# Additive attention scores as pairs of 64-row products, with new instruction orders on all engines of a two-layer graph-attention kernel

## The chip, the cores and the metric

One core of one Trainium2 (trn2) chip runs the whole program. The metric is the device time of one execution in microseconds (us), measured on the chip; the kernel before takes 1107.0 us, the median of 3 runs (1106.53 to 1108.12). The engines are called PE (TensorE), DVE (VectorE), ACT (ScalarE), POOL (GpSimd) and SP (SyncE, which here only issues DMAs). Each runs its own list of instructions in order and waits on semaphores for the others.

## What is computed

64 graphs of 128 nodes with 256 features share one adjacency matrix. Two residual layers with layer norm follow each other.

```python
# L0: four-head additive attention, then one head over the 1024 features, then a feed-forward block
Wh = einsum('bnf,hfo->bhno', x, W)
f1 = einsum('bhno,ho->bhn', Wh, a[:, :O]); f2 = einsum('bhno,ho->bhn', Wh, a[:, O:])
e = f1[:, :, :, None] + f2[:, :, None, :]
e = where(e > 0, e, 0.01 * e);  e = where(adj > 0, e, -1e9)
h = elu(einsum('bhnm,bhmo->bhno', softmax(e), Wh))          # 4 heads, concatenated
out = elu(the same with W_out, a_out, one head)
y = relu(out @ w1 + b1) @ w2 + b2 + out
x = layernorm(x + layernorm(y) * gamma + beta)
# L1: dot-product attention with 8 heads of 32, masked by adj
x = layernorm(x + softmax(mask(q k^T / sqrt(32))) v @ Wo.T + bo)
```

## The kernel before, in words

The 64 graphs are worked in 32 groups of two. A group passes through stages that lie some iterations apart (`LAGS`, L61): X loads and splits `x` and makes the additive score parts `f_t`; A is the four-head attention of L0 (`add_scores`, `wh`, softmax, `gat`); B its second attention (`wh2`, `f2`, `add2`, `gat2`); D the feed-forward block, two layer norms and the products `q` and `k`; C the dot-product attention (`qk_scores`, softmax, `v`, `mha`); E the output product `proj` and the last layer norm; O stores. X has lag 0, A 1, B 2, D 3, C 4, E 5, O 6. So one iteration works on six groups at once, one in each stage.

Most products take fp32r operands that are split into a high and a low part (high x high, high x low, low x high), so a product of 256 features is six instructions for one output. ACT makes the high parts, DVE (for `gat` of graph 0: POOL) the low ones. Transposes, `gat`, `gat2`, `qk_scores` and `mha` take plain fp32. `qk_scores` (L471) uses four groups of 32 rows of the array, `mha` (L661) four groups of 32 columns; everything else uses the whole array.

The order of the work is written by hand, once for each engine: the function `body` of PE (L700 to L787), ACT (L1034), POOL (L1259) and DVE (L1574) lists the steps of an iteration, and `iterations` (L324) runs the first 8 unrolled, then a hardware loop of 12 turns of two. After the 32nd, each engine has a hand-written list for the remaining stages of the last five groups (`last[0]` to `last[4]`, PE L790 to L860, DVE L1688 to L1795). `PRODUCTS` (L68) gives each product its PSUM bank (d0 and d1 are two banks wide, b4 to b7 one) and the semaphore of its last reader; a product waits for the last reader of the product that had the bank before it. `LAST_PLACES` (L82) replaces banks near the end.

The steps that the change and the prediction touch:

- `add_scores(hp, g)` (L458): for two of the four heads, two products `f_t` x `pick_r` and two `pick_r` x `f_t`, each 128 rows and 256 columns wide, added up in one bank. `f_t` holds the eight score parts in rows 0 to 7 (high) and 32 to 39 (low, made by `f_low` on DVE, L1540, from 8 rows), and products with the weights' low parts in rows 64 to 71. ACT's `slope` (L874), DVE's `leaky` (L1342) and `add_minus_max` (L1348), ACT's `add_exp` (L893) and DVE's `add_normalise` (L1457) follow, then `probs_transposed` (L557) on PE, `probs_copy` on ACT and `gat_product` (L609).
- `head_score_weights` (L1317): the weights of `f_t`, made once at the start from `pick` rows and head scores.
- POOL's sums of 128x256: `x_beta` (L1212), `h_plus_b2` (L1219) and `x1_plus_bo` (L1247); its wide step `gat_low_0` (L1254); small steps `y_deviation`, `y1_deviation`, `y2_deviation`, `y2_shift`.
- DVE's masked minimum, `add_minus_max` (both operands in SBUF) and `qk_minus_max` (L1362, scores in PSUM, mask in SBUF), one instruction of 128x128 for each head and graph.

```python
def add_scores(hp, g, it):
    pe.wait_ge(*read(f"add_scores_{hp}", it, g))
    ps = at(f"add_scores_{hp}", g)
    by_graph = ps[:, 0:512].rearrange("p (h b m) -> p b h m", h=2, b=G)
    for b in range(G):
        pe.matmul(by_graph[:, b], f_t[:, b, :], pick_r[:, 2 * hp:2 * hp + 2, :],
                  start=(b == 0), stop=False, skip_group_check=True)
    for h in range(2):
        mm = pe.matmul(ps[:, h * G * P:(h + 1) * G * P], pick_r[:, HA + 2 * hp + h, :],
                       f_t[:].rearrange("p b n -> p (b n)"), start=False, stop=True, skip_group_check=True)
```

## Time and profile before

| | |
|---|---|
| median of 3 runs | 1107.0 us (1106.53 to 1108.12) |
| the profiled execution, its own time | 1107.02 us |
| its span in the trace | 1105.2 us |
| granted PE clock over the span | 0.999 of full |
| busy PE / DVE / ACT / POOL | 1072.4 / 972.0 / 879.2 / 361.0 us |

The span runs from the first to the last instruction in the trace; the measured time also holds what lies around it. Busy time counts an engine while an instruction runs on it. PE instructions overlap in the pipe, so the trace gives a matmul a longer duration than its distance to the next one; that distance, from start to start, is what a matmul costs in a full stream. In a timeline equal instructions in a row are merged into one line, with their number behind the x.

### The profile page before, as it was taken

To read this page: it belongs to the slowest core of one execution; us is meant where nothing else is said; L and a number is where in the kernel's file an instruction comes from. 1 tells how busy PE (TensorE), PEld (TensorE's weight loads), DVE (VectorE), ACT (ScalarE), POOL (GpSimd) and SP (SyncE) were. 2 spreads that over 40 slices of the span, in tenths; PEclk is the share of its full clock that TensorE was granted. 3 is DMA by queue.
4 is the path that set the end of the run, shared out by engine and by line. 5 is a ranking of instruction groups with operands and counts; after the bars stand their busy time and mean duration, and the time that the engine had idled before them with its cause. 6 is when DMAs were issued, how large, how long until landed. Compare 5 with 4: busy or idle time off the path is not lost.

```text
span 1105.2 us, 27666 instructions
## 1 busy us (share of the span) xinstructions
PE 1072.4 (97%) x9622; PEld 1003.5 (91%) x9622; DVE 972.0 (88%) x3404; ACT 879.2 (80%) x2736; POOL 361.0 (33%) x494
## 2 busy tenths in 40 slices
PE   8989999999999999999999999999999999999985
PEld 8878999999999999999999999999999999999975
DVE  4578888999998999998899999899999899998897
ACT  5558878878877888887887887887887788888676
POOL 1332333322333322333323233333233332233442
PEclk9999999999999999999999999999999999999999
DMA  8000000010000000000000000000000000000000
GB/s 279 20 20 21 21 30 2 29 30 30 29 28 13 16 28 28 28 28 27 1 28 28 28 28 28 0 28 28 28 28 28 7 21 28 28 19 20 1 21 30
DMA packets 27893, 32.37 MB, mean 29 GB/s; under 512 B 2710, under 2 KB 23450, under 8 KB 27594
## 3 DMA queue, kind: packets, MB, share of 16 engines
q1 hardware_dynamic: 27200, 31.47, 9.2%
q8 instruction: 25, 0.41, 0.2%
q10 hardware_dynamic: 650, 0.34, 0.1%
q14 instruction: 18, 0.15, 0.0%
HBM read 23.41 MB, written 8.39 MB: 29 GB/s over the span
## 4 chain that ended last, share of the span: by engine, by line
PE 91%; DVE 3%; ACT 3%; issue 1%; DMA 0%; POOL 0%; POOLq 0%; DVEq 0%; ACTq 0%
PE b L445 24%; PE d L436 16%; PE b L452 12%; PE d L615 11%; PE d L573 5%; PE b L436 4%; PE b L689 3%; PE d L484 3%; PE b L670 3%; PE b L563 2%; PE b L463 1%; PE b L466 1%; PE b L626 1%; PE b L533 1%; PE b L606 1%
## 5 line engine op out<-in xcount | busy, mean ns | idle before, releaser
L907 ACT ACTIVATE qk_p<-d,qk_max 128x128 f32<-128x128 f32 x480 | 171.3, 436 | 1.1 <-DVE qk_max L1368 1.1
L1222 POOL TENSOR_TENSOR h_res<-h_res,b_r 128x256 f32<-128x256 f32 x64 | 51.6, 826 | 309.9 <-ACT h_res L937 309.9
L907 ACT ACTIVATION_READ_ACCUMULATOR qk_p<-d,qk_max 128x1 f32 x480 | 132.8, 277 | 0.0
L615 PE MATMUL d<-add_pt,wh 128*128 128x128 f32 x1024 | 127.6, 278 | 0.5 <-issue 0.3
L615 PEld LDWEIGHTS d<-add_pt,wh 128*128 128x128 f32 x1024 | 119.1, 192 | 7.0 <-issue 6.3
L445 PE MATMUL b<-wo_w_high,gat_gp_high 128*128 128x258 f32 x504 | 123.8, 283 | 1.0 <-issue 1.0
L445 PE MATMUL b<-wo_w_low,gat_gp_high 128*128 128x258 f32 x504 | 123.8, 283 | 0.0
L1208 POOL TENSOR_TENSOR vare<-mv,eps 128x2 f32<-128x2 f32 x96 | 33.9, 353 | 273.8 <-DVE mv L1339 273.8
L1368 DVE CUSTOM_DVE_ANT_0 d<-d,mask 128x128 f32<-128x128 f32 x480 | 120.8, 326 | 0.3 <-issue 0.3
L1256 POOL TENSOR_TENSOR gat_gp_low<-gat_g,gat_gp_high 128x1024 fp32r<-128x1024 f32 x32 | 76.1, 2378 | 119.5 <-ACT gat_gp_high L997 119.5
L942 ACT ACTIVATE wh<-d 128x1024 f32<-128x1024 f32 x64 | 67.9, 1063 | 52.0 <-PE d L436 51.9
L897 ACT ACTIVATE add_p<-add_p,add_max 128x128 f32<-128x128 f32 x256 | 101.9, 499 | 7.9 <-DVE add_max L1353 7.9
L436 PE MATMUL d<-wh_w_high,x_t_high 128*128 128x512 f32 x256 | 101.8, 398 | 1.6 <-issue 1.6
L436 PE MATMUL d<-wh_w_high,x_t_low 128*128 128x512 f32 x256 | 101.4, 396 | 0.0
L436 PE MATMUL d<-wh_w_low,x_t_high 128*128 128x512 f32 x256 | 101.4, 396 | 0.0
L445 PEld LDWEIGHTS b<-wo_w_high,gat_gp_high 128*128 128x128 f32 x504 | 95.4, 189 | 1.0 <-issue 1.0
L445 PEld LDWEIGHTS b<-wo_w_low,gat_gp_high 128*128 128x128 f32 x504 | 95.2, 189 | 0.0
L1353 DVE CUSTOM_DVE_ANT_0 add_p<-add_p,mask 128x128 f32<-128x128 f32 x256 | 87.8, 403 | 0.0
L1525 DVE SCALAR_TENSOR_TENSOR gat_g<-gat_e,d 128x1024 f32<-128x1024 f32 x64 | 78.0, 1219 | 5.7 <-ACT gat_e L981 4.4
L897 ACT ACTIVATION_READ_ACCUMULATOR add_p<-add_p,add_max 128x1 f32 x256 | 75.9, 297 | 0.0
L1435 DVE TENSOR_TENSOR qk_p<-qk_p,qk_rec 128x1024 f32<-128x1024 f32 x60 | 73.7, 1229 | 1.1
L1210 POOL TENSOR_TENSOR rstd<-vare,power 128x2 f32<-128x2 f32 x96 | 70.3, 732 | 7.5
(249 smaller groups left out, 3532.2 us busy)
## 6 DMA issues: line engine op xcount, KB each, us to landing
x_in<-in_xT SPq DMA_DIRECT2D x32, 256.0 KB, 3.2
x_res<-in_x SPq DMA_DIRECT2D x32, 256.0 KB, 3.2
out_x<-out_s SPq DMA_DIRECT2D x31, 256.0 KB, 2.2
gat_g<-in_W_headsT SPq DMA_DIRECT2D x1, 1024.0 KB, 5.3
wh<-in_W_heads SPq DMA_DIRECT2D x2, 512.0 KB, 8.8
qk_p<-in_W_outT SPq DMA_DIRECT2D x1, 1024.0 KB, 10.4
shared<-in_W_out SPq DMA_DIRECT2D x1, 1024.0 KB, 12.7
qk_pt<-in_w SPq DMA_DIRECT2D x2, 256.0 KB, 9.0
```

Source lines behind the costliest of these rows:

```text
L436: mm = pe.matmul(dst, lhs[a][k], rhs[b][k], start=(k == 0 and i == 0), stop=(k == n - 1 and i == 2))
L445: pe.matmul(dst, *pair, start=(k == 0 and w is weights[0]), stop=False)
L452: mm = pe.matmul(dst, *pair, start=False, stop=(k == n - 1))
L615: mm = pe.matmul(ps[:, k * P:(k + 1) * P], wh[:, b, k * P:(k + 1) * P], add_pt[:, k // KC, b, :], start=True, stop=True)
L897: a = act.activation(t, t, ACT.Exp, bias=add_max[:, j:j + 1], scale=-1.0, accum_out=add_sum[:, j:j + 1])
L907: a = act.activation(qk_p[:, r, ob, b, :], at(f"qk_scores_{half}", g)[:, j * P:(j + 1) * P], ACT.Exp, bias=mx[:, j:j + 1], scale=-1.0, acc ...
L1210: pool.tensor_tensor(rstd[:], vare[:], power[:], ALU.pow).then_inc(rstd_ready, 1)
L1256: pool.tensor_tensor(flat(gat_gp[1][:, 0], "k n"), gat_g[:, 0, :], flat(gat_gp[0][:, 0], "k n").bitcast(F32), ALU.subtract).then_inc(pool_ ...
L1353: d = dve.tensor_tensor_reduce(out=p, in0=p, in1=mask4[:, 0, :], scale=-1.0, scalar=3e38, op0=ALU.add, op1=ALU.min, accum_out=add_max[:, j ...
L1368: d = dve.tensor_tensor_reduce(out=s, in0=s, in1=mask4[:, 0, :], scale=-1.0, scalar=3e38, op0=ALU.add, op1=ALU.min, accum_out=mx[:, j:j + 1])
L1435: dve.tensor_tensor(t, t, rec.unsqueeze(2).broadcast_to([P, 2 * OB * G, P]), ALU.mult)\
L1525: dve.scalar_tensor_tensor(out=gat_g[:, b], in0=gat_e[:, b], scalar=1.0, in1=at(f"gat_{b}", g)[:], op0=ALU.min, op1=ALU.max).then_inc(dve_ ...
```

## The change

`add_scores` does both pairs of heads at once. `f_t` and `pick_r` hold the eight score parts and their low parts in both halves of the 128 rows; heads 0 and 1 use rows 0 to 63, heads 2 and 3 rows 64 to 127, and the eight products alternate between the halves and between two banks. One semaphore says that both are done. `head_score_weights` makes four copies instead of two, `pick` is loaded in six pieces instead of two, and `f_low` becomes one instruction over all 128 rows with a per-row factor (0 or -1, `low_rows`).

The orders of all engines are written anew. The loop covers iterations 8 to 29 (22 of them); iterations 0 to 7 and everything after 29 are lists of single steps (`group[n]`, `last[n]`), in which steps of neighbouring groups are mixed; banks outside the loop come from a longer table, `OTHER_PLACES`. The preparation of the weights is spread over these lists: the low part of the second half of `wh`'s weights moves from POOL to DVE, the first load is split in two. POOL's body takes `x1_plus_bo` before `y2_deviation` instead of behind `y2_shift`, DVE's takes `y2_moments` last, and in the lists some POOL sums wait for a DVE step (`y2_ready`, `y_added`).

```diff
-            def add_scores(hp, g, it):
-                pe.wait_ge(*read(f"add_scores_{hp}", it, g))
-                ps = at(f"add_scores_{hp}", g)
-                by_graph = ps[:, 0:512].rearrange("p (h b m) -> p b h m", h=2, b=G)
+            def add_scores(g, it):
+                for hp in range(2):
+                    pe.wait_ge(*read(f"add_scores_{hp}", it, g))
+                halves = [(hp, at(f"add_scores_{hp}", g), slice(hp * HALF, (hp + 1) * HALF)) for hp in range(2)]
                 for b in range(G):
-                    pe.matmul(by_graph[:, b], f_t[:, b, :], pick_r[:, 2 * hp:2 * hp + 2, :],
-                              start=(b == 0), stop=False, skip_group_check=True)
+                    for hp, ps, rows in halves:
+                        by_graph = ps[:, 0:512].rearrange("p (h b m) -> p b h m", h=2, b=G)
+                        pe.matmul(by_graph[:, b], f_t[rows, b, :], pick_r[rows, 2 * hp:2 * hp + 2, :],
+                                  start=(b == 0), stop=False, skip_group_check=True)
                 for h in range(2):
-                    mm = pe.matmul(ps[:, h * G * P:(h + 1) * G * P], pick_r[:, HA + 2 * hp + h, :],
-                                   f_t[:].rearrange("p b n -> p (b n)"), start=False, stop=True,
-                                   skip_group_check=True)
-                mm.then_inc(pe_done[f"add_scores_done_{hp}"], 1)
+                    for hp, ps, rows in halves:
+                        mm = pe.matmul(ps[:, h * G * P:(h + 1) * G * P], pick_r[rows, HA + 2 * hp + h, :],
+                                       f_t[rows].rearrange("p b n -> p (b n)"), start=False, stop=True,
+                                       skip_group_check=True)
+                mm.then_inc(pe_done["add_scores_done"], 1)
...
             def f_low(g):
                 dve.wait_ge(act_done["f_t_high"], g.plus(1).value())
-                low = flat(f_t[LOW:LOW + 2 * HA], "b n")
-                dve.tensor_tensor(low, at("f_t", g)[LOW:LOW + 2 * HA, 0:G * P], low.bitcast(F32), ALU.subtract)\
-                    .then_inc(dve_done["f_t_low"], 1)
+                rows = flat(f_t[:], "b n")
+                dve.scalar_tensor_tensor(out=rows, in0=rows.bitcast(F32), scalar=low_rows[:, 0:1], in1=at("f_t", g)[:, 0:G * P],
+                                         op0=ALU.mult, op1=ALU.add).then_inc(dve_done["f_t_low"], 1)
...
-            pool.wait_ge(prepared["wh_high"], 2)
-            pool.tensor_tensor(wh_w[1][:, 1], stage_w[:, O1:2 * O1], wh_w[0][:, 1].bitcast(F32), ALU.subtract)\
-                .then_inc(prepared["wh_low_1"], 1)
...
-            act.dma_start(pick_f[0:LOW + 2 * HA], pick).then_inc(prepared["masks_landed"], 16)
-            act.dma_start(pick_f[HALF:HALF + 2 * HA], pick[0:2 * HA]).then_inc(prepared["masks_landed"], 16)
+            for row in (0, 2 * HA, LOW, HALF, HALF + 2 * HA, HALF + LOW):
+                act.dma_start(pick_f[row:row + 2 * HA], pick[0:2 * HA]).then_inc(prepared["masks_landed"], 16)
```

The loop of PE and that of POOL and DVE, after the change (ACT's follows the same pattern; stages in brackets):

```
PE    h_t(D) v(C) qk_scores(C) ffn1(D) add_scores(A) wh2_1(B) wh2_0(B) ffn2(D) wh_0(A) f2_t(B) wh_1(A) qk_probs_t_0(C)
      [wait add_norm(A)] p_t_1(A) p_t_0(A) proj(E) add2_scores(B) qk_probs_t_1(C) gat_0(A) gat_1(A) p2_t(B) x1_t(D)
      mha(C) gat2(B) k(D) q(D) f(X)
POOL  x_beta(D) h_plus_b2(D) y_deviation(D) y1_deviation(D) x1_plus_bo(D) y2_deviation(E) y2_shift(E) gat_low_0(A)
DVE   gat2_low(D) gat_low_1(B) qk_minus_max_1(C) qk_minus_max_0(C) leaky_0(A) leaky_1(A) hid_low(D) add_minus_max_1(A)
      qk normalise_0(C) wh2_values_1(B) y_sum(D) wh2_values_0(B) add_minus_max_0(A) f2_parts(B) y_rows(D) y_moments(D)
      f2_copy(B) qk normalise_1(C) add_normalise(A) y_scale(D) y1_rows(D) y2_sum(E) y1_moments(D) add2_minus_max(B)
      y2_rows(E) add2_normalise(B) x1_rows(D) gat_0(A) x1_low(D) gat_1(A) x_low(X) mha_low(C) gat2(B) gat_high_1(A)
      f_low(X) y2_moments(E)
```

PE's loop before ran: add_scores_0, add_scores_1, qk_scores, proj, ffn1, wh2_0, h_t, ffn2, wh2_1, wh_0, wh_1, p_t_0, p_t_1, qk_probs_t_0, v, f2_t, gat_0, x1_t, add2_scores, qk_probs_t_1, f, q, mha, gat_1, p2_t, k, gat2.

## Rows read from the trace of the kernel before

**Rows 1.** The page: busy time of each engine, and the chain that ended last.
```profile
PE 1072.4 (97%) x9622; PEld 1003.5 (91%) x9622; DVE 972.0 (88%) x3404; ACT 879.2 (80%) x2736; POOL 361.0 (33%) x494
...
PE 91%; DVE 3%; ACT 3%; issue 1%; DMA 0%; POOL 0%; POOLq 0%; DVEq 0%; ACTq 0%
```

**Rows 2.** The chain in order of time (start us, us, what), first and last of 27.
```profile
135.90 5.62 PE d L436 x24
...
990.23 5.62 PE d L436 x24
```

**Rows 3.** Windows: busy time of each engine in the steady stretch, with the columns.
```profile
core 0: us, PE busy (x) PEld busy (x) DVE busy (x) ACT busy (x) POOL busy (x), PEclk, DMA share, GB/s
...
135.90:990.23 854.33, 849.77 (x7723) 798.09 (x7723) 780.75 (x2731) 704.58 (x2212) 282.41 (x390) 1.00 0.08 24
```

**Rows 4.** Windows: the start and the end, same columns.
```profile
20.00:130.00 110.00, 101.62 (x819) 93.65 (x818) 80.42 (x267) 75.36 (x204) 33.17 (x32) 1.00 0.11 33
...
1050.00:1090.00 40.00, 32.97 (x372) 29.43 (x371) 37.76 (x178) 33.66 (x125) 16.22 (x25) 1.00 0.06 22
```

**Rows 5.** Timeline of PE around `add_scores` and `qk_scores`, with the columns.
```profile
start us, us, engine line op out<-in xcount [idle before <-releaser]
...
517.32 0.48 PE L463 MATMUL b<-pick_r,f_t 128*128 128x256 f32 x2
...
518.44 1.17 PE L484 MATMUL d<-k_s,q_s 32*128 32x128 f32 x32
519.54 0.39 PE L445 MATMUL b<-wp_w_high,mha_t_high 128*128 128x256 f32 x1
```

**Rows 6.** Timeline of PE from `p_t` to the first `gat` product.
```profile
535.69 1.03 PE L563 MATMUL b<-ident,add_p 128*128 128x128 f32 x8
536.56 1.04 PE L573 MATMUL d<-ident,qk_p 128*128 128x128 f32 x8
537.35 0.36 PE L436 MATMUL b<-wv_w_high,x_t_high 128*128 128x256 f32 x1
537.55 0.28 PE L436 MATMUL b<-wv_w_low,x_t_high 128*128 128x256 f32 x1
...
538.91 0.38 PE L606 MATMUL b<-ident,f 128*4 128x128 f32 x2
539.13 1.95 PE L615 MATMUL d<-add_pt,wh 128*128 128x128 f32 x16
```

**Rows 7.** Timeline of PE from the last products of `q` to `mha`.
```profile
544.06 0.40 PE L452 MATMUL b<-x_t_low,wq_w_high 128*128 128x256 f32 x2
544.63 1.08 PE L670 MATMUL b<-qk_pt,v_s 128*32 128x128 f32 x32 [0.17 <-issue]
```

**Rows 8.** Timeline of DVE: both normalisations and `f2_copy`.
```profile
533.90 0.20 DVE L1459 RECIPROCAL add_rec<-add_sum 128x8 f32<-128x8 f32 x1
534.14 1.23 DVE L1462 TENSOR_TENSOR add_p<-add_p,add_rec 128x1024 f32<-128x1024 f32 x1
...
538.91 1.22 DVE L1435 TENSOR_TENSOR qk_p<-qk_p,qk_rec 128x1024 f32<-128x1024 f32 x1
...
540.70 0.41 DVE L1499 CAST f_t<-b 4x256 fp32r<-4x256 f32 x1
```

**Rows 9.** Timelines of DVE and POOL: `add_minus_max` and `mha_low` beside POOL's work.
```profile
527.55 0.29 DVE L1353 CUSTOM_DVE_ANT_0 add_p<-add_p,mask 128x128 f32<-128x128 f32 x1
...
527.76 0.82 DVE L1353 CUSTOM_DVE_ANT_0 add_p<-add_p,mask 128x128 f32<-128x128 f32 x1
...
548.00 0.88 DVE L1549 SCALAR_TENSOR_TENSOR mha_t_low<-b,bv_c,mha_t_high 128x256 fp32r<-128x256 f32 x2 [1.33 <-ACT mha_t_high L1015]
...
527.60 1.58 POOL L1222 TENSOR_TENSOR h_res<-h_res,b_r 128x256 f32<-128x256 f32 x2 [10.13 <-ACT h_res L937]
...
546.59 2.37 POOL L1256 TENSOR_TENSOR gat_gp_low<-gat_g,gat_gp_high 128x1024 fp32r<-128x1024 f32 x1 [3.17 <-ACT gat_gp_high L997]
```

**Rows 10.** The chain in order of time at the start: where it waited.
```profile
18.14 1.58 issue
...
38.14 0.99 issue
```

**Rows 11.** Timeline of ACT's queue: the longest of its DMA issues for `pick`.
```profile
3.35 0.72 ACTq L870 DMA_DIRECT2D add_p<-in_pick  x1
```

1740 lines of the change are left out of this document (1242 added, 498 removed), and 74 rows, old and new, of tables (LAST_PLACES, OTHER_PLACES, PRODUCTS).

## The prediction

> **What bounds the kernel now.** I read the page first: TensorE (PE) is busy 97% of the span, VectorE (DVE) 88%, ScalarE (ACT) 80%, and the chain that ended last lies on PE for 91% of it [rows 1]. A busy PE could still be a PE that is held up, so the second view is the chain in order of time: the 24 products of `wh` open a new iteration at 135.90 and, 26 iterations later, at 990.23 [rows 2]. That is 854.33 / 26 = 32.86 us for each, and in the same stretch the table of windows has PE busy 849.77 of 854.33 us, DVE 780.75 and ACT 704.58 [rows 3]. So in the steady part PE is the bound: an iteration costs what PE's products cost plus what switching between them costs, about 0.17 us of an iteration is idle PE, and DVE has some 2.8 us to spare. At both ends this isn't so: between 20 and 130 us PE is idle 8.4 us [rows 4], and between 1050 and 1090 it is DVE that is full (37.76 of 40 us) while PE has 7.0 us idle [rows 4].
>
> **Additive scores.** The eight products of `add_scores` take from 517.32 to 518.44, 1.12 us [rows 5]. A 256-column product follows the last after 0.12 us (`v`: 537.55 to 538.91 for eleven, less the switch at the end) [rows 6], so the eight are 0.96 us and 0.16 us is switching. The change makes eight products of 64 rows, alternately on the lower and the upper half of the array and into two PSUM banks. The trace has no pair of 64-row tiles. The nearest row is `qk_scores`, 32 instructions on four groups of 32 rows in 1.10 us, 0.138 us for four [rows 5]; a plain fp32 instruction of the same 128 columns costs 0.79 / 8 = 0.10 us in a transpose [rows 6]. Four tiles side by side thus cost little more than one. I bound a pair from below by one product (0.12 us) and from above by the quad's 0.14 us: four pairs are 0.48 to 0.56 us, the saving is 0.40 to 0.48, and I take 0.44 us: 32 groups x 0.44 = **14.1 us**. If the pairs don't overlap at all, nothing is saved; that is a rival.
>
> **Switches.** PE pays when it goes from fp32r products to fp32 ones (transposes, `gat`, `qk`) and back: `p_t`, first after `wh`, takes 0.87 us for what `qk_probs_t_0` behind it does in 0.79, and the first product of `v` holds the next up 0.20 us where 0.12 is usual [rows 6]: 0.08 us either way. Going into the column tiles of `mha` is dearer: the last product of `q` begins 0.12 us after 544.06, `mha` at 544.63, 0.33 us more than usual [rows 7]. Leaving `mha` aside, I count 13 changes of kind in an iteration now and 10 in the new loop: 3 x 0.08 = 0.24 us saved. But `add_scores` now stands between `ffn1` and `wh2`, both on the full array, and brings two changes of tile. Their price is between nothing and `mha`'s 0.33 us each; the nearest row is the entry to `qk_scores`, also a split by rows, whose share of the 1.12 us above is no more than 0.08. I take 0.08 each, so 0.24 - 0.16 = 0.08 us is left, x 22 looped iterations = **1.8 us**. The Trainium skill (TensorEngine Tiling (Array Packing), Key Properties) says that changing the tiling mode, not just the tile, drains the engine. By that rule each of the two edges may cost what `mha`'s does, and the sum would come out some 16 us worse; the trace shows such a drain at `mha` and none at `qk_scores`.
>
> **New waits in the loop.** PE's new order is free of waits only if the others keep up, so I went along it with the durations of the old iteration. The narrowest place I found is `probs_transposed` behind `add_norm`. PE issues `f2_t`, `wh_1` (half of the 5.62 us of both) and `qk_probs_t_0` before it: 0.22 + 2.81 + 0.79 = 3.82 us [rows 2, 6]. DVE meanwhile needs `f2_t`'s end (0.38), then `f2_copy` 0.41, the reciprocal and product of `qk` (0.20 + 1.22) and those of `add_normalise` (0.20 + 1.23), 3.64 us in all [rows 6, 8]. Some 0.2 us remain for four semaphores. I put 0 to 0.5 us of wait on an iteration and take 0.1, since elsewhere I found 0.2 us or more: 22 x 0.1 = **2.2 us lost**. Queued behind that wait on PE are `proj`, `add2_scores` and both `gat`, for which ACT and DVE wait in turn. The enlarged `f_low` (128 rows instead of 8) becomes an instruction like `mha_low`'s, 0.44 us (two in 0.88 [rows 9]), no longer than other 256-column ones on DVE. It runs at the end of DVE's iteration, before `qk_scores` may reuse its bank, by my walk with half a microsecond of room: nothing; without that room PE would wait for the rest of its 0.44 us.
>
> **POOL's sums.** While POOL adds `b2` (two sums from 527.60 on, 1.58 us), an `add_minus_max` that reads `add_p` and the mask, both in SBUF, takes 0.82 us, the one before it 0.29; `mha_low`, with one operand in PSUM, isn't stretched while POOL runs `gat_low_0` over it (546.59, 2.37 us) [rows 9]. The new orders put the sums beside `qk_minus_max`, which reads PSUM. Two stretched instructions give DVE back 2 x 0.53 = 1.06 us an iteration. DVE isn't the bound, so in the loop this is worth nothing by itself; it pays for the tighter order.
>
> **The start.** Work that the change leaves as long as it was but issues in another order can win only idle PE. The chain holds 1.58 us before the first `wh` product (there PE waits for POOL's low part of the weights, which moves to DVE) and 0.99 us before the first `wh2` [rows 10]; the idle PE from 20 to 130 us is 8.4 us, the 0.99 included [rows 4], and the 1.58 lies just ahead. Against it stand four more DMA issues on ACT's queue (0.72 us each at most [rows 11], ahead of `x_high` and, once they land, of `pick_copy`; the users of both also wait for the head weights, so nothing, and up to 2 us if that cover is gone), one more on SP's (as much once; the loads behind it land later, hidden by the same wait) and two more small copies on DVE (0.20 us each, as the reciprocal [rows 8], on the path). Bounds: 10 us won, 2.4 lost. I take **6 us**, over half, because most of those gaps have `wh` work of a later group that could fill them, which the new list pulls up.
>
> **The end.** The last 15 us are one chain of latencies that the change keeps. Of the 7.0 us before it, DVE sets the pace [rows 4]; the new list lets the last three groups' DVE work begin within the last PE-bound iterations, which have 2.8 us of DVE room each, and loses stretched sums. Bounds: 0 to 8 us, I take **4 us**.
>
> **Sum.** 14.1 + 1.8 - 2.2 + 6 + 4 = 23.7 us off the span of 1105.2: 1081.5. The profiled execution took 1107.02 us, 1.8 more than its span and equal to the median, 1107.0: 1083 us.
>
> **Rivals.**
> (1) *The tile changes drain.* Each of the two edges costs 0.33 rather than 0.08 us: 32 x 0.5 = 16 us worse, 1099. For it: `mha`; against: `qk_scores`. Chance 0.11. The drain rule named above is this case.
> (2) *The pairs run one after another*, so the change does not do what it says: 14 us back, 1097. For it: four tiles already cost 0.138 us and not 0.10, so something serialises; against: that is far from four times. Chance 0.06.
> (3) *The sums land on DVE after all*, and it is slower. `add_normalise` has only some 0.2 us of room, and `add_minus_max` lies on the way to it. If both `h_plus_b2` and `x_beta` fall beside it, it is stretched by 2 x 1.06 = 2.1 us, and PE waits for nearly all of that before `probs_transposed`: 22 x 2.1 = 46 us, 1129. It decides from 24 / 22 = 1.1 us an iteration. For it: at the end of POOL's iteration `gat_low_0` stands behind `y2_deviation`, and that now waits for DVE's last step, `y2_moments`, so `x_beta` and `h_plus_b2` behind both start later; against: by my walk they are through about 0.8 us before `add_minus_max(1)` begins. Chance 0.05.
> (4) *The ends give nearly all that they have*: 16 to 18 us instead of 10 and no waits in the loop, 1073. For it: both ends are now listed step by step; against: DVE stays full there. Chance 0.07.
>
> **How the numbers follow.** The forecast has the remaining 0.71, and its own bounds (pairs 0.40 to 0.48, waits 0 to 0.5, start -2.4 to 10, end 0 to 8) make 1076 to 1095 of it. The range 1073 to 1099 takes in all but rival 3 and the outer parts. Faster by over 0.2% (2.2 us, about what a measurement of this kernel can tell from no change) are all cases but rival 3 and a sliver where waits eat the gain: 0.93; same 0.02; slower 0.05.
>
> **What would show it.** In the loop, the `wh` products of successive iterations should be 32.3 to 32.5 us apart and PE busy all but 0.3 us of it; the eight products of `add_scores` should start in pairs and take 0.5 to 0.75 us with their edges; no `add_minus_max` beside a POOL sum should exceed 0.3 us; the first loop iteration should stand about 6 us earlier. An idle PE before `add_scores` or `wh2` would show the drain, one before `p_t` rival 3. If the period is still 32.8 us, I am wrong on the main term.

## The result, and the profile after

The kernel after the change takes 1094.59 us (median of four runs, 1094.10 to 1096.48); the kernel before took 1106.76 beside it (1104.80 to 1108.12). The ratio is 0.9895, with a 95% interval of 0.9875 to 0.9914: faster, by 12.2 us where the forecast had 23.7.

The page of the changed kernel, its busy times and the chain that ended last:

```profile
PE 1061.7 (97%) x9622; PEld 986.9 (90%) x9622; DVE 948.4 (87%) x3494; ACT 886.8 (81%) x2735; POOL 365.7 (33%) x496
...
PE 89%; DVE 6%; ACT 2%; issue 1%; DMA 1%; POOL 1%; SPq 0%; POOLq 0%; ACTq 0%; DVEq 0%
```

PE is busy 10.7 us less than in [rows 1], but DVE's share of the chain has doubled from 3% to 6%: something now waits for DVE that did not before. To see where, I cut the span at the first PE step of iteration 8, the first looped one, and of iteration 30, the first behind the loop. Before the change that step is `add_scores`, at 221.58 and 944.47 us; after it, it is `h_transposed`. The timeline of PE after the change, both places:

```profile
216.66 0.65 PE L581 MATMUL b<-ident,shared 128*128 128x128 f32 x4 [1.53 <-ACT k_s L1233]
...
925.70 0.60 PE L581 MATMUL b<-ident,shared 128*128 128x128 f32 x4
```

| stretch | before | after | change | forecast |
|---|---|---|---|---|
| start, up to the 22 looped iterations | 221.58 | 216.66 | -4.92 | -9.1 |
| the loop, 22 iterations | 722.89 | 709.04 | -13.85 | -9.2 |
| end, to the last instruction | 160.73 | 166.80 | +6.07 | -5.3 |
| span | 1105.2 | 1092.5 | -12.7 | -23.7 |

(The cuts fall at nearly the same amount of PE work: 1698 matmuls stand ahead of the first one before the change, 1703 after it. The forecast's terms are put where they fall: seven groups' pairs and the start's 6 us in the first row, 22 x (0.44 + 0.08 - 0.10) in the second, three groups' pairs and the end's 4 us in the third.) An iteration went from 32.86 to 709.04 / 22 = 32.23 us. The windows of the changed kernel show the same three stretches:

```profile
core 0: us, PE busy (x) PEld busy (x) DVE busy (x) ACT busy (x) POOL busy (x), PEclk, DMA share, GB/s
0.00:20.00 20.00, 15.14 (x82) 14.61 (x82) 6.49 (x16) 5.36 (x6) 0.98 (x12) 0.72 0.94 295
20.00:130.00 110.00, 106.79 (x859) 97.61 (x859) 90.86 (x307) 84.87 (x254) 36.15 (x34) 0.99 0.13 37
216.90:925.90 709.00, 709.00 (x6536) 662.23 (x6535) 632.74 (x2372) 600.62 (x1868) 243.61 (x331) 1.00 0.08 25
925.90:1092.50 166.60, 145.76 (x1384) 134.02 (x1382) 141.55 (x541) 125.74 (x408) 59.28 (x84) 0.97 0.06 20
```

Three things are to be seen. In the loop PE is never idle (709.00 of 709.00 us): the new orders made no wait. The idle PE between 20 and 130 us fell from 8.4 us [rows 4] to 3.2, about as forecast, but the first 20 us got worse: PE is busy 15.14 us of them (before: 16.93), and the first `wh` product starts at 21.39 us instead of 19.72. The granted clock of this stretch is 0.72 on the mean, so for a good part at the lower of its levels (1.2 GHz of 2.4). The same window of the kernel before says 1.00, but its products say otherwise for a part of it: its first two `f` products, at 14.06 us, take 0.80 us, as the same two do here (0.79 at 14.08), and its products take the 0.40 us of the higher level from 17.4 us on, those of the changed kernel from 22.4. And in the end PE is idle 20.8 us (the kernel before: 16.9 of 160.6).

The additive scores are now four pairs. The timeline of PE around them in the changed kernel:

```profile
511.08 0.40 PE L497 MATMUL b<-gat_gp_low,w_w_high 128*128 128x256 f32 x2
511.41 0.51 PE L510 MATMUL b<-pick_r,f_t 64*128 64x256 f32 x4
511.75 0.40 PE L514 MATMUL b<-f_t,pick_r 64*128 64x256 f32 x4
512.08 0.39 PE L490 MATMUL b<-wo_w_high,gat_gp_high 128*128 128x258 f32 x1
512.30 0.28 PE L490 MATMUL b<-wo_w_low,gat_gp_high 128*128 128x258 f32 x1
```

Start to start, eight products take 0.67 us instead of 1.12 [rows 5]. But the two products ahead of them hold 0.33 us where two usually hold 0.24 (0.12 each [rows 6]), and the one behind them 0.22 instead of 0.12. Rival 1 had asked for an idle PE here; the trace shows none, the price sits in the products' distances.

### The profile page after: what moved, and what is told of

The parts are those of the page before. It is cut to its first block, busy times and chain, and to the rows that moved or that the text cites. A ratio compares the mean times of both kernels' runs of the same rounds, so it can differ in the third digit from the quotient of the medians.

```text
span 1092.5 us, 27696 instructions
## 1 busy us (share of the span) xinstructions
PE 1061.7 (97%) x9622; PEld 986.9 (90%) x9622; DVE 948.4 (87%) x3494; ACT 886.8 (81%) x2735; POOL 365.7 (33%) x496
## 4 chain that ended last, share of the span: by engine, by line
PE 89%; DVE 6%; ACT 2%; issue 1%; DMA 1%; POOL 1%; SPq 0%; POOLq 0%; ACTq 0%; DVEq 0%
PE b L490 24%; PE d L481 16%; PE b L497 12%; PE d L663 9%; PE d L621 5%; PE b L481 4%; PE d L532 3%; PE b L718 3%; PE d L737 2%; PE b L611 2%; PE b L581 1%; PE b L674 1%; PE b L510 1%; PE d L490 1%; DMA wh<-in_W_heads 1%
## 5 line engine op out<-in xcount | busy, mean ns | idle before, releaser
L1661 POOL TENSOR_TENSOR vare<-mv,eps 128x2 f32<-128x2 f32 x96 | 28.2, 293 | 504.7 <-DVE mv L1889 504.6
L1138 ACT ACTIVATION_READ_ACCUMULATOR qk_p<-d,qk_max 128x1 f32 x480 | 136.3, 284 | 0.0
L490 PE MATMUL b<-wo_w_high,gat_gp_high 128*128 128x258 f32 x512 | 129.1, 289 | 2.1 <-DVE y L1991 1.9
L490 PE MATMUL b<-wo_w_low,gat_gp_high 128*128 128x258 f32 x512 | 126.0, 283 | 0.0
L663 PE MATMUL d<-add_pt,wh 128*128 128x128 f32 x1024 | 121.9, 276 | 0.6 <-issue 0.3
L481 PE MATMUL d<-wh_w_high,x_t_high 128*128 128x512 f32 x256 | 104.1, 407 | 0.0
L1663 POOL TENSOR_TENSOR rstd<-vare,power 128x2 f32<-128x2 f32 x96 | 95.6, 996 | 7.5
L1184 ACT ACTIVATE qk_pt<-d 128x1024 f32<-128x1024 f32 x60 | 62.2, 1039 | 42.5 <-PE d L621 42.5
L1704 POOL TENSOR_TENSOR x1b<-x,bo_r 128x256 f32<-128x256 f32 x64 | 48.7, 783 | 76.6 <-DVE x L2043 51.4
## 6 DMA issues: line engine op xcount, KB each, us to landing
qk_pt<-in_w SPq DMA_DIRECT2D x2, 256.0 KB, 10.7
```

The lines of the kernel that those rows point to most:

```text
L481: mm = pe.matmul(dst, lhs[a][k], rhs[b][k], start=(k == 0 and i == 0), stop=(k == n - 1 and i == 2))
L490: pe.matmul(dst, *pair, start=(k == 0 and w is weights[0]), stop=False)
L663: mm = pe.matmul(ps[:, k * P:(k + 1) * P], wh[:, b, k * P:(k + 1) * P], add_pt[:, k // KC, b, :], start=True, stop=True)
L1138: a = act.activation(qk_p[:, r, ob, b, :], at(f"qk_scores_{half}", g)[:, j * P:(j + 1) * P], ACT.Exp, bias=mx[:, j:j + 1], scale=-1.0, acc ...
L1663: pool.tensor_tensor(rstd[:], vare[:], power[:], ALU.pow).then_inc(rstd_ready, 1)
```

## The experiments

Diffs are against the changed kernel (against the one before where that is said); ratios are to the kernel before, with 95% intervals.

**1. The pairs alone** (against the kernel before; the copies of the head weights and the bigger `f_low` come with them).

```
-            def add_scores(hp, g, it):
-                pe.wait_ge(*read(f"add_scores_{hp}", it, g))
+            def add_scores(g, it):
+                for hp in range(2):
+                    pe.wait_ge(*read(f"add_scores_{hp}", it, g))
...
-                    pe.matmul(by_graph[:, b], f_t[:, b, :], pick_r[:, 2 * hp:2 * hp + 2, :],
+                    for hp, ps, rows in halves:
+                        pe.matmul(by_graph[:, b], f_t[rows, b, :], pick_r[rows, 2 * hp:2 * hp + 2, :],
```

> The kernel before with the 64-row pairs alone: one add_scores step in the old place, ahead of qk_scores, with f_low over 128 rows and the weights in four copies; every order as before. My theory: a pair saves by itself what the trace of after shows (1.12 us down to 0.67, 0.45 us), so 32 x 0.45 = 14.4 us off, about 1092.5 us, with a period of 32.4 us; then all the new orders together are worth nothing over the whole run, the loop's 4 us being given back at the end. Rival 1: beside qk_scores, where tiles of 64 rows follow on tiles of 32, the edges cost more than in the new place: 0.25 us saved, 1099 us. Rival 2: the pairs save nothing without the new orders: 1107 us.

Measured: 1109.2 us, ratio 1.0024 (1.0012 to 1.0036): nothing won, and the 26 iterations of [rows 2] take 854.79 us instead of 854.33. The timeline of PE in this kernel, and then of ACT:

```profile
516.31 1.13 PE L693 MATMUL b<-add_pt,wh 128*128 128x128 f32 x8
517.37 0.50 PE L466 MATMUL b<-pick_r,f_t 64*128 64x256 f32 x4
517.71 0.40 PE L470 MATMUL b<-f_t,pick_r 64*128 64x256 f32 x4
518.04 0.39 PE L488 MATMUL d<-k_s,q_s 32*128 32x128 f32 x4
```

```profile
516.38 0.84 ACT L1004 ACTIVATE k_s<-b,bk_c 128x256 f32<-128x256 f32 x2 [0.22 <-PE b L453]
...
518.15 0.60 ACT L878 ACTIVATE add_p<-b 128x512 f32<-128x512 f32 x1
```

The products did shrink, from 1.12 to 0.67 us, and PE waits for the difference elsewhere. The first wait is in the first line: eight products of `gat2` hold 1.06 us where they held 0.88, because `add_scores` now needs both of its banks at once and one of them is emptied by `k_copy`, which ends at 516.38 + 0.84 = 517.22. The others are behind it: `v` to `f2_t` takes 1.77 us instead of 1.56 [rows 6], as `f2_t` waits for DVE's `f2_parts`, whose last step in this kernel is:

```profile
538.44 0.20 DVE L1494 TENSOR_TENSOR f<-wh,f 128x4 f32<-128x4 f32 x1
```

`f2_t` starts at 538.78, 0.14 us behind the end of this step, and in the kernel before, where it ends at 538.76, it starts 0.15 us behind it (538.91 [rows 6]): PE stood at this limit already. Why DVE doesn't come sooner is in the last line of the timeline of ACT. ACT's first copy of the scores begins 0.78 us after the first product of `add_scores`, exactly as in the kernel before (517.32 and 518.10): half of the eight used to be enough for it, now it needs all eight. From there a chain runs through ACT and DVE to `f2_parts`, and DVE is full on it. The windows of the kernel before, over this part of one iteration:

```profile
518.30:538.70 20.40, 20.40 (x173) 19.00 (x173) 20.02 (x83) 16.90 (x64) 2.63 (x5) 1.00 0.13 39
```

DVE is busy 20.02 of 20.40 us (the columns are those of the windows above): the "2.8 us to spare" of the prediction are an average over the iteration, and this part has none of them.

**2. The halves one after the other.** If the overlap needs products issued in alternation, half by half must lose it.

```
-                for b in range(G):
-                    for hp, ps, rows in halves:
+                for hp, ps, rows in halves:
+                    for b in range(G):
...
-                for h in range(2):
-                    for hp, ps, rows in halves:
+                    for h in range(2):
```

> The kernel after with the four products of heads 0 and 1 first and then those of heads 2 and 3, all else the same. My theory: what is saved comes from two 64-row products running side by side, which needs neighbours on different halves; in this order only the one neighbour at the change overlaps. The eight take 1.0 to 1.1 us, the period rises from 32.23 to 32.6 us, and the time to 1094.6 + 32 x 0.4 = 1107 us. Rival: the saving comes from products of half the rows, wherever they stand: 1095 us.

Measured: 1096.05 us, ratio 0.9905 (0.9887 to 0.9924), nothing lost that is clear of the noise, and an iteration of the loop takes 32.23 us as before this edit. The timeline of PE in this kernel:

```profile
511.88 0.51 PE L510 MATMUL b<-pick_r,f_t 64*128 64x256 f32 x4
512.23 0.41 PE L513 MATMUL b<-f_t,pick_r 64*128 64x256 f32 x4
512.56 0.39 PE L490 MATMUL b<-wo_w_high,gat_gp_high 128*128 128x258 f32 x1
```

All four products of line 510 stand ahead of the first of line 513, though the lower half's four (two of line 510, two of line 513) were issued ahead of the upper half's four: the upper half's products overtake the lower's. The two halves run side by side in either order of issue, and my expectation was wrong. So this kernel does not measure what serial products would cost.

**3. The new orders alone.** The changed kernel with the 128-row `add_scores` of before.

```
-                        pe.matmul(by_graph[:, b], f_t[rows, b, :], pick_r[rows, 2 * hp:2 * hp + 2, :],
+                        pe.matmul(by_graph[:, b], f_t[:, b, :], pick_r[:, 2 * hp:2 * hp + 2, :],
```

> The kernel after with add_scores as before (eight products of 128 rows, heads 2 and 3 first, one semaphore each, f_low over 8 rows, the weights in two copies), all orders as after. My theory: in the new orders PE alone is the bound, so the 0.45 us of every group come back whole: period 32.23 + 0.45 = 32.7 us, 1094.6 + 32 x 0.45 = 1109 us. Together with the run of the pairs alone (1109 us) this says that neither half of the change gains anything alone. Rival: the orders alone bring the gain of the loop and the pairs nothing: period 32.3 us, 1095 to 1097 us.

Measured: 1097.4 us, ratio 0.9918 (0.9900 to 0.9935). The orders alone bring 9.1 of the 12.2 us; the interval overlaps that of the change, but the slowest of its four runs (1096.48 us) is faster than the fastest here (1096.90), and the iterations differ too. The chain has the `gat` products of successive iterations 32.35 us apart (240.01 to 919.37 in 21 steps) where the kernel before needs 32.86 and the changed one 32.23. Its timeline of PE around `add_scores`:

```profile
512.69 0.40 PE L497 MATMUL b<-gat_gp_low,w_w_high 128*128 128x256 f32 x2
512.92 0.41 PE L510 MATMUL b<-pick_r,f_t 128*128 128x256 f32 x2
...
513.64 0.40 PE L513 MATMUL b<-f_t,pick_r 128*128 128x256 f32 x2
513.89 0.28 PE L490 MATMUL b<-wo_w_high,gat_gp_high 128*128 128x258 f32 x1
514.00 0.28 PE L490 MATMUL b<-wo_w_low,gat_gp_high 128*128 128x258 f32 x1
```

Here nothing is paid at the borders: 0.23 us for the two products ahead, 0.97 for the eight, 0.11 for the one behind. Beside the paired version this prices the tile change. At 0.12 us a pair the four pairs are 0.48 us; from 511.08 to 512.30 the changed kernel takes 1.22 us, and without any border it would be 2 x 0.12 + 0.48 + 0.12 = 0.84. So 0.38 us for two edges, 0.19 each, about half of it on the product ahead of the edge and half on the one behind. The pairs save 0.48 us and pay 0.38 back. The iterations say the same: 32.35 - 32.23 = 0.12 us.

Set beside the kernel before step by step (from the start of one step's first product to the next step's), these orders save 0.34 us on `q`, which no longer stands ahead of `mha`, and pay 0.15 of it on `x1_t`, which now does; 0.15 on `add_scores`, which now has products of its own kind on both sides; 0.12 on `k` and 0.13 on `ffn2`; and 0.08 to 0.09 each on `f2_t`, `add2_scores`, `f` and `p_t`. They pay 0.16 on the two halves of `qk_probs_t`, 0.10 on `ffn1` and 0.08 on `p2_t`. That is -1.07 + 0.49 = -0.58 us, against the -0.51 of a whole iteration; smaller differences, `v` with 0.06 the largest, make up the rest. This is read off the trace; no run changes one border alone. The entry to `mha` in the changed kernel's timeline of PE:

```profile
533.12 0.60 PE L674 MATMUL b<-ident,x 128*128 128x128 f32 x4
533.64 0.43 PE L718 MATMUL b<-qk_pt,v_s 128*32 128x128 f32 x8
```

Four transposes usually hold 0.40 us, these 0.52: entering the column tiles from transposes costs 0.12 us, where it cost 0.33 from a 256-column product [rows 7].

**4. The pairs alone, with DVE's minima moved** (against experiment 1: `add_minus_max` ahead of the second `qk_minus_max`, and ACT's `add_exp` ahead of the second `qk_exp`). It asks whether the stretched minima of [rows 9] close before's loop.

```
                 if C:
                     qk_minus_max(0, g["C"])
-                    qk_minus_max(1, g["C"])
+                if A:
+                    add_minus_max(0, g["A"])
+                    add_minus_max(1, g["A"])
...
+                if C:
+                    qk_minus_max(1, g["C"])
```

> The pairs alone in the orders of before, with one exchange: DVE's two add_minus_max stand where qk_minus_max of the second half stood, and this one last, beside POOL's h_plus_b2 (ACT's add_exp ahead of the second qk_exp likewise). My theory: in the orders of before DVE runs without a break from leaky to f2_parts, nearly 20 us, and this stretch, not PE, closes the period of 32.87 us; the minimum stretched by POOL's sum (0.82 us instead of 0.29) stands in it. With the exchange no minimum of two SBUF operands is over 0.3 us, the stretch is 0.5 us shorter, and the period falls to 32.4 us, the time to 1095 to 1098 us. Rival 1: POOL's sum is no part of the bound: period 32.87 us, 1109 us. Rival 2: the later second half of the softmax makes PE wait at its transposes: slower, 1112 us.

Measured: 1116.83 us, ratio 1.0087 (1.0063 to 1.0110). All minima are 0.29 us and DVE's stretch got 1 us shorter, but the second `qk_exp` comes later, and `wh` waits for the bank that it empties (6.19 us instead of 5.58): 33.11 us an iteration. The edit put a new wait in place of the old, so it doesn't settle the question.

**5. The pairs alone, with POOL's sums held back** (against experiment 1). The same question without touching the exponentials: `h_plus_b2` waits until the minima are through, and DVE takes work that needs no sum first.

```
             def h_plus_b2(g, minima=None):
+                if minima is not None:
+                    pool.wait_ge(dve_done["add_max_1"], minima.plus(1).value())
...
+                if E:
+                    y2_rows(g["E"])
+                if C:
+                    qk_sums(0, g["C"])
+                    qk_normalise(0, g["C"])
                 if D:
                     y_sum(g["D"])
```

> The pairs alone in the orders of before, with POOL's h_plus_b2 held until the second add_minus_max is done, and DVE's y_sum and y_rows moved behind the row statistics of E and the first normalisation of qk, so that they don't wait for it. No bank gets a later reader, as it did in the exchange of the minima. My theory: DVE's unbroken stretch from leaky to f2_parts closes the period of 32.87 us; the minimum next to POOL's sum is 0.5 us shorter, and the period falls to 32.4 us, the time to 1095 to 1098 us. Rival: another chain closes it: 32.8 us or more, 1107 us or more.

Measured: 1115.52 us, ratio 1.0090 (1.0072 to 1.0107), 33.06 us an iteration, 0.19 more. The minima are no longer stretched and `add_normalise` ends 0.5 us sooner, though the first `qk` product beside POOL's held sums takes 1.79 us instead of 1.23. What replaced them, in this kernel's timelines of POOL, DVE and PE in turn:

```profile
539.33 1.56 POOL L1216 TENSOR_TENSOR rstd<-vare,power 128x2 f32<-128x2 f32 x1
```

```profile
539.10 1.23 DVE L1471 TENSOR_TENSOR add_p<-add_p,add_rec 128x1024 f32<-128x1024 f32 x1
540.92 0.88 DVE L1478 SCALAR_TENSOR_TENSOR y<-y,mv,gamma_r 128x256 f32<-128x256 f32 x2 [0.59 <-POOL rstd L1216]
...
544.21 0.20 DVE L1496 TENSOR_TENSOR f<-wh,f 128x4 f32<-128x4 f32 x1
```

```profile
544.56 0.38 PE L610 MATMUL b<-ident,f 128*4 128x128 f32 x2 [0.36 <-DVE f L1496]
```

POOL's `rstd`, a power of 256 numbers that takes 0.69 to 0.74 us in the loop of the kernel before, takes 1.56 beside DVE's product of two SBUF tensors, and DVE then waits 0.59 us for it. `f2_parts` (the third DVE line) ends 0.19 us later in its iteration, and the iteration is 0.19 us longer. This miss adds to experiment 1 what its trace could only suggest. With the old orders the loop is closed by a chain: `add_scores`, ACT's copy, 20 us of DVE with a POOL step in it, `f2_parts`, `f2_t`, PE's products up to `k`, `k_copy`, and the next `add_scores`. The delay on DVE came through one to one here, and PE work taken off beside it was worth nothing there. Neither run made the chain faster, as each edit brought a new wait, so what a shorter chain would give is not shown.

**6. The end: POOL's sums moved off DVE's work.** The changed kernel's end, timelines of DVE, POOL and PE in turn:

```profile
957.04 1.25 DVE L2080 CAST gat_gp_high<-gat_g 128x1024 fp32r<-128x1024 f32 x1
...
960.14 3.32 DVE L1972 TENSOR_TENSOR gat_gp_low<-gat_g,gat_gp_high 128x1024 fp32r<-128x1024 f32 x1
963.38 0.68 DVE L1895 TENSOR_TENSOR add_p<-b,add_p 128x512 f32<-128x512 f32 x1
```

```profile
957.71 2.32 POOL L1704 TENSOR_TENSOR x1b<-x,bo_r 128x256 f32<-128x256 f32 x2
960.00 2.37 POOL L1709 TENSOR_TENSOR gat_gp_low<-gat_g,gat_gp_high 128x1024 fp32r<-128x1024 f32 x1
962.34 2.38 POOL L1669 TENSOR_TENSOR xb<-x_res,beta_r 128x256 f32<-128x256 f32 x2
```

```profile
964.71 0.39 PE L490 MATMUL b<-wo_w_high,gat_gp_high 128*128 128x258 f32 x1 [1.86 <-DVE y L1991]
```

`gat_low_1` on DVE takes 3.32 us, where in the end of the kernel before it takes 1.21; the cast ahead of it takes 1.25 instead of 0.73, and POOL's sums beside them 2.3 instead of 1.4. PE, at its first product behind them, has waited 1.86 us for DVE. The `add_p` sum right behind, with one operand in PSUM, is not stretched (0.68 us) with POOL's sums still running. The edit:

```
+            gat_low_0(last[2])
             x1_plus_bo(last[4])
+            pool.wait_ge(dve_done["y_ready"], NG - 3)
-            gat_low_0(last[2])
             x_beta(last[3])
```

> The kernel after with POOL's list at the end changed in two places: gat_low_0 of the third last group ahead of the h_plus_b2 of the group before, where POOL is idle, and x1_plus_bo and x_beta behind a wait for y_sum, so that no POOL step of two SBUF operands runs beside gat_low_1. My theory: the collision at 957 to 964 us stretches three DVE steps by 3.2 us and gives PE 2.15 us of idle time before wh2 and add_scores; gat_low_1 falls from 3.32 to 1.2 us, and the time to 1092.3 to 1093 us. Rival: the time is set by what follows and the idle time only moves: 1094.6 us, with the PE idle of the end the same in sum. A third way: the sums come too late for y_scale: slower, 1096 us.

Measured: 1092.18 us, ratio 0.9871 (0.9852 to 0.9889). The timelines of POOL and DVE in this kernel:

```profile
956.06 2.40 POOL L1709 TENSOR_TENSOR gat_gp_low<-gat_g,gat_gp_high 128x1024 fp32r<-128x1024 f32 x1 [3.37 <-ACT gat_gp_high L1228]
```

```profile
960.91 1.19 DVE L1973 TENSOR_TENSOR gat_gp_low<-gat_g,gat_gp_high 128x1024 fp32r<-128x1024 f32 x1
```

1.19 us again, and the end of the span takes 162.9 us instead of 166.8: this one collision is 4 of the 6 us lost there. (The whole is 2.4 us shorter by the medians, with intervals that just overlap; the end of the loop comes 1.4 us later in this profiled execution.)

**7. The end: before's lists.** The changed kernel with two more looped iterations and, behind them, the four engines' ending and the banks of the kernel before (the first steps of each list are put in the new loop's order). The core of it, with PE's first steps:

```
-    LAST = NG - 2
+    LAST = NG
...
-            h_transposed(last[4], None)
-            v_product(last[5], None)
...
+            h_transposed(last[2], None)
+            v_product(last[3], None)
+            qk_scores(last[3], None)
+            add_scores(last[0], None)
+            ffn1(last[2], None)
```

> The kernel after with its loop run to iteration 31 and, behind it, the end lists and banks of before on all engines; only the first five products of PE, and ACT's and DVE's steps that go with them, stand in the order of the new loop. My theory: the end's 6 us are lost by the new end lists themselves. From the start of iteration 30 to the end 166.6 us pass in after and 160.6 in before, and the old lists with some 0.6 us less in each of the last two looped iterations should need 159 to 161: 925.9 + 160 + 2 us outside the span = 1087 to 1089 us. Rival: the loop hands more work over to the end than before's did, so that the old lists lose the same: 1094 to 1096 us.

Measured: 1089.62 us, ratio 0.9849 (0.9834 to 0.9864): 5 us better than the change, and the end takes 162.2 us. So 4.6 of the 6.07 us lost there are the new lists' own; the other 1.4 stay with before's lists behind the new loop, and no run explains them. Windows of the same 20 us, first the changed kernel, then this one:

```profile
945.00:965.00 20.00, 17.79 (x175) 16.79 (x174) 19.28 (x34) 14.46 (x26) 10.48 (x10) 1.00 0.05 18
```

```profile
945.00:965.00 20.00, 20.00 (x219) 19.09 (x217) 17.68 (x67) 16.62 (x34) 7.61 (x10) 1.00 0.02 6
```

With the new end list DVE is full of 34 long instructions and PE does 175; with the loop running on, DVE does 67 in less time and PE 219 without a gap. The new list of the end is a loss by itself.

**8. The end: order of two waits, and the clock.** Two further suspects. First, `f2_parts` and `v` earlier:

```
+            v_product(last[2], None)
             f2_transposed(last[0], None)
...
-            v_product(last[2], None)
...
+            f2_parts(last[1])
...
-            f2_parts(last[1])
```

> The kernel after with two steps of the end moved: DVE's f2_parts of the second last group directly behind its last wh2_values, and PE's v of the third last group ahead of f2_transposed of the last. My theory: PE's waits for f2_parts (0.77 us at 1007 us and 1.01 us at 1038 us) are waits of the order; they go, and the time falls by 1 to 1.8 us, to 1093 us. Rival: the last stages are one chain of latencies in which the time saved on PE is waited for later: 1094.6 us.

Measured: 1095.45 us, ratio 0.9909 (0.9885 to 0.9933). Both waits for `f2_parts` (0.77 and 1.01 us) are gone, and two others of 1.8 us (for DVE) and 1.2 us (for ACT) stand in their place.

Second, PE's granted clock, which falls to 0.91 where PE has short pauses. Dummy transposes fill three of the waits and leave the rest as it is:

```
+            def keep_clock(ps, n):
+                for _ in range(n):
+                    pe.transpose(ps[:, 0:P], ident[:], ident[:])
...
-            f2_transposed(last[0], None)
+            f2_transposed(last[0], None, 8)
```

> The kernel after with dummy transposes of PE in its waits near the end, each into the bank that the next product takes: 8 ahead of f2_transposed, 4 ahead of add2_scores and 32 ahead of x1_transposed of the last group. My theory: PE's granted clock falls to half after those waits (1039 to 1043 and 1063 to 1067 us), on the chain of the last group; kept up, it gives back 1.5 to 3 us: 1092 to 1093 us. Rival: the products at half clock are short beside ACT's and DVE's steps on this chain, and little comes back: 1094 to 1095 us.

Measured: 1094.43 us, ratio 0.9891 (0.9876 to 0.9906). Windows of the end, the changed kernel and then this one:

```profile
1025.00:1045.00 20.00, 18.26 (x183) 17.17 (x183) 17.17 (x76) 13.89 (x53) 8.73 (x13) 0.91 0.05 16
1045.00:1065.00 20.00, 15.55 (x167) 14.28 (x166) 16.07 (x65) 14.43 (x44) 8.63 (x14) 0.96 0.04 14
```

```profile
1025.00:1045.00 20.00, 19.25 (x204) 17.90 (x203) 18.10 (x78) 14.43 (x53) 8.66 (x13) 1.00 0.05 16
1045.00:1065.00 20.00, 18.26 (x199) 17.25 (x199) 15.55 (x60) 14.09 (x40) 8.63 (x14) 1.00 0.05 15
```

The clock stays at 1.00 here and the time doesn't move. But the lower level went elsewhere: over 965 to 985 us the clock is 0.91 in this kernel (the changed one: 1.00), and over 1080 to 1092 us, in the last chain, 0.70 (0.95). So what the lower clock costs the end is not shown.

**9. The start: head weights first.** DVE makes the score weights before the low part of `wh`'s.

```
+            head_score_weights()
...
-            head_score_weights()
```

> The kernel after with DVE's head_score_weights ahead of the low part of the weights of wh, all else the same. My theory: the first f product waits 3.20 us because its weights are queued on DVE behind a step that waits for W_heads, and in that time PE's granted clock falls, so that the products behind it run at half speed. The f product moves from 14.08 to about 11.3 us, the clock of the first 20 us from 0.72 to over 0.9, the first wh product from 21.4 to 18 to 19 us, and the time falls by 2.5 to 3 us to 1092 us. Rival: out_scores or add_scores then wait for a load or for f_low, and the start gains less than 0.5 us: 1094.3 us.

Measured: 1096.41 us, ratio 0.9913 (0.9897 to 0.9930). The timeline of PE in this kernel:

```profile
10.95 0.79 PE L490 MATMUL b<-x_t_high,wf_w 128*128 128x256 f32 x2
...
15.30 3.54 PE L748 MATMUL b<-ao_cols,qk_p 128*128 128x2 f32 x16 [3.13 <-DMA qk_p<-in_W_outT]
```

The first products came 3.1 us sooner (14.08 in the changed kernel) and PE then waited 3.13 us for the load of `W_outT`, behind which the list has everything else. Behind that idle time the 16 products run at the lower clock: 3.54 us, where the kernel before has 16 of them in 1.84. The changed kernel has the same, 3.55 us, and an idle PE of 3.20 us ahead of 14.08. The idle time is not what brought the clock down: its windows are at 0.50 from 10 us on in both kernels, and PE goes idle only at 12.2 and 10.9 us.

**10. The start: `out_scores` later as well.** The same, with `out_scores(0)` behind the first `wh`, a dozen products in its place whose results nothing uses, and the last of DVE's `out_score_weights` behind `add_normalise`.

```
-            out_scores(0)
+            keep_busy(12, "b6")
...
+            out_scores(0)
...
-            out_score_weights(0, 1, 1)
...
+            out_score_weights(0, 1, 1)
```

> The kernel after with DVE's head_score_weights first and out_scores of the first half behind the first two wh products (DVE takes it behind add_normalise of group 0); 12 dummy products of PE stand in its place, while PE waits for f_low. My theory, after the run with the weights first alone: what holds the start up is out_scores, which waits for W_outT until 15.3 us and then runs at half clock ahead of add_scores. The first add_scores moves from 20.2 to about 16 us, the first wh product from 21.4 to about 17 us, and the time falls by 3 to 4 us, to 1091 us. Rival: the work behind waits for ACT, DVE and loads all the same, and under 1 us is left of it: 1094 us.

Measured: 1093.02 us, ratio 0.9889 (0.9866 to 0.9913). The first `add_scores` moves from 20.23 to 16.20 us and the first `gat` product from 31.06 to 28.21, but the loop begins only 2.2 us earlier (214.47), and in the profiled executions of the two kernels below, which have the same start, not earlier at all (217.24 and 216.90). By the medians it is 1.6 us better than the change, with intervals that overlap. What takes the lead back between 30 and 215 us stays open.

**11. Versions with both ends mended.** The first has the edits of experiments 10 and 6 together, the later `out_scores` and the moved POOL sums:

> The kernel after with two of the edits that gained alone: POOL's end list without the collision (2.4 us) and the start with the head score weights first and out_scores later (1.6 us). If the two are independent, 1090.6 us. Rival: the start's gain is within its own scatter and does not add: 1092.2 us.

Measured: 1091.36 us, ratio 0.9852 (0.9836 to 0.9867). The second has those of 10 and 7, so before's end in place of the moved sums:

> The kernel after with the two edits that gained most: the start with the head score weights first and out_scores behind the first wh products, and the end lists and banks of before. If start and end are independent, 1089.6 - 1.6 = 1088.0 us. Rival: the start's gain is lost on the way to the loop: 1089.6 us.

Measured: 1088.28 us, ratio 0.9839 (0.9821 to 0.9857). Faster than the kernel before and than the change; beside experiments 6 and 7 the intervals overlap, so the start's part isn't settled by them.

## Why the prediction was right or wrong

Faster was right, and the time lies within the range, but only half of the gain came. All five terms of the sum were off, in both directions, and two steps failed outright: the price of the tile changes (0.19 us an edge and not 0.08), and the end, where a loss was excluded and 6 us were lost.

- **Additive scores, -14.1 us.** The pairs overlap as assumed: a pair costs what one product does, 0.12 us. What failed is the price of the two edges, which the sum has among the switches: I took 0.08 us an edge from `qk_scores`, and for the 22 looped groups of 32 only, and an edge costs 0.19. With their edges the pairs were forecast to save 14.1 - 22 x 0.16 = 10.6 us; they save 0.12 us a group in the loop (32.35 to 32.23), and 2.8 us of the kernel's time (1097.4 to 1094.59).
- **Rival 1** was priced at 0.33 an edge, so the truth lies in the middle of it and the forecast, and its sign, an idle PE, didn't come. By the drain rule of the Trainium skill (TensorEngine Tiling (Array Packing), Key Properties) a change of the tiling mode drains the engine. The trace agrees in that both edges cost something, 0.19 us each, but has no idle PE ahead of either; as it models the ends of PE's products, it doesn't settle whether a drain is what is paid. `qk_scores` was not the wrong neighbour, I read it wrongly: the 1.12 us of `add_scores` end where it begins, so they hold only the half of its edge that falls on the product ahead. The trace of the kernel before, in two narrow windows, has the other half:

```profile
518.23 0.28 PE L466 MATMUL b<-f_t,pick_r 128*128 128x256 f32 x1
518.44 0.39 PE L484 MATMUL d<-k_s,q_s 32*128 32x128 f32 x4
518.65 0.40 PE L484 MATMUL d<-k_s,q_s 32*128 32x128 f32 x8
```

  The last `add_scores` product holds 0.21 us where 0.12 is usual, and the first four of `qk_scores` hold 0.21 where four usually hold 0.11 (from 518.65 to 519.32 there are six fours): 0.19 us for this edge too.
- **Switches, -1.8 us.** Mis-sized: without the tile edges 22 x 0.24 = 5.3 us were forecast, and the orders alone save 0.51 us an iteration, 11.2 us in the loop. "Leaving `mha` aside" was the step that failed, as `mha` moved behind transposes and its entry got some 0.2 us cheaper; the changes of kind brought somewhat more than the 0.24 counted.
- **New waits, +2.2 us.** None came: PE is busy 709.00 of 709.00 us. `probs_transposed` does not wait.
- **The loop** as a whole won 13.9 us instead of 9.2, from the other part of the change than I said. The sentence that failed is "in the steady part PE is the bound": it was true of the sums and not of the chain, and so experiment 1, the pairs alone, won nothing. "DVE isn't the bound" fell with it: PE was full, and DVE stood in a closed loop with it. In the new orders what the pairs save on PE came through (0.10 us by the products, 0.12 an iteration), so there this slip cost the forecast nothing.
- **The start, -6 us.** The gaps between 20 and 130 us went as forecast (5.2 us), but I looked only at them. Ahead of 20 us PE waits 3.20 us for the head weights, and the new list puts 16 products that need the `W_outT` load in front of `add_scores`, at the lower clock, so that the first `wh` starts 1.7 us later than before. Together with the seven groups' pairs (forecast 3.1 us) the start won 4.9 instead of 9.1.
- **The end, -4 us.** Failed outright, in sign. "Bounds: 0 to 8 us" excluded a loss, on the ground that the new list uses DVE's room and "loses stretched sums". It made new ones: it put POOL's sums beside DVE's two-operand work, one place costing 4 us. That is the mechanism of **rival 3**, which I had worked out for the loop and didn't carry to the end. In the loop rival 3 is false. The view of one line, `add_minus_max` of the changed kernel in the loop (ns, shortest, median, longest):

```profile
L1903 DVE CUSTOM_DVE_ANT_0 add_p<-add_p,mask x176: 277/285/291, 226.5 to 907.8; 128x128 f32<-128x128 f32 x176
```

- **Rival 2** is false: eight products start within 0.67 us, and alone, at 0.12 us each, they would need 0.96. **Rival 4** is false; the ends gave 4.9 and took 6.1.

Together, like for like: the pairs with their edges were some 7 us short in the trace (32 x 0.12 = 3.8 for 10.6), the end some 10 and the start some 2 us worse than said; the orders gave 6 us more and the waits that did not come 2.2. That is 11 us, what the forecast is off by in the span (12.7 for 23.7). That the time still lies within the range is in part luck: misses of 8 us on one side stood against 19 on the other, and most of the gain came from the term that was put at 1.8 us.

## What to carry to other kernels

An engine that is 99% busy isn't yet the bound: before pricing a saving on it, follow the chain from the first result of the saved instruction round to its next turn, and see whether another engine is full all along a part of it (windows of one part of an iteration show that, windows of many don't). Price a change of tile from a place where the products on both sides are seen singly, since half of it falls on the next product. And lay every list that is written anew, the end's too, beside the list of the engine that stretches its instructions (here POOL's beside DVE's), step by step, for a gain in order is soon lost to one stretched instruction (`gat_low_1` at the end, 3.32 us for 1.21, in a collision that cost 4).

## What the runs showed of the hardware that was not expected

- Products on the upper and the lower 64 rows run side by side even when all four of one half are issued ahead of the other's four (experiment 2). A pair costs 0.12 us, as one product of 128 rows.
- A change to 64-row tiles and one back cost 0.19 us each, spread over the products on both sides of the edge, and so does the change to the 32-row tiles of `qk_scores`. Entering the column tiles of `mha` costs 0.33 us on the product ahead when that is a 256-column product and 0.12 when it is a transpose.
- POOL and DVE slow each other down, and by more than the 0.29 to 0.82 us of a minimum: from 1.21 to 3.32 us for a DVE step, from 0.69 to 1.56 for POOL's power of 256 numbers. Even tiny steps suffer. The changed kernel's timeline of DVE, while POOL adds `b2` from 1005.28 to 1006.95:

```profile
1005.58 0.71 DVE L2035 CAST f<-wh 128x4 fp32r<-128x4 f32 x1
1006.33 0.64 DVE L2037 TENSOR_TENSOR f<-wh,f 128x4 f32<-128x4 f32 x1
```

These take 0.14 and 0.20 us in the loop of the kernel before. The price looks like a wait for the other engine's instruction to end rather than a slower pace: the two end about where POOL's two sums do, and the `rstd` of 1.56 us began inside DVE's product and ended 0.56 us after it, while in the kernel before one that began 0.08 us ahead of such a product (538.83) took its 0.69. No experiment tested that reading. The Trainium skill (GPSIMD Engine Reference, Specifications) puts such contention on DVE instructions in a 2-port mode or with two operands in SBUF; the trace agrees, with the sum that reads PSUM at 0.68 us beside the same POOL work. Whether the one-operand cast above runs in such a mode, no run here shows.
